# One 26 by 26 gram per sample on TensorE's column quarters, in place of one 52 by 52 gram per two samples on its halves

### What does this kernel compute?

```python
combined = concatenate([dense[:, None, :], embeddings], axis=1)      # 2048 x 27 x 128
inter = einsum('bfd,bgd->bfg', combined, combined)                   # a gram per sample
z = concatenate([dense, inter[:, iu, ju]], axis=1)                   # iu, ju: the pairs f < g
h = concatenate([z, dense], axis=1)                                  # 607 columns
h = maximum(h @ W_top1 + b_top1, 0)                                  # 512
h = maximum(h @ W_top2 + b_top2, 0)                                  # 256
y = h @ W_top3                                                       # 1
```

### What does the change do?

A gram is now one sample's: 26 columns of ET stand still and 26 stream, and the four samples of a group of four go to the four quarters of 32 columns. A fill is 64 such grams in one bank of PSUM, where it was 16 of two samples, so a duo has 4 fills for 8. No unwanted blocks arise; ScalarE copies a whole fill to S by itself, and VectorE's masked copy is gone. ET lies as sample by feature, and a copy to it writes up to four neighbouring features of each sample. A gram step stands behind a lookup step in the list where it stood ahead of one, and the weights are awaited one half earlier.

```diff
--- before.py
+++ after.py
@@ -22,10 +22,9 @@
     NG, NS = len(gathered), len(small)
     F = 1 + NG + NS
 
-    PAIR = 2
-    M = PAIR * (F - 1)
-    LANE = P // 2
-    MT = LANE + M
+    M = F - 1
+    LANE = P // GROUP
+    MT = P - LANE + M
     H1, H2 = W1_dense.shape[-1], W2.shape[-1]
     M1, M2 = H1 // P, H2 // P
     PARTS = M1 + M2 + 1
@@ -33,7 +32,7 @@
     TILES = 2 * DUOS
     T_GROUPS = TILES * NG // 4
     SLOTS = 5
-    G_SIZE = 8
+    G_SIZE = 16
     G_FILLS = DUO // GROUP // G_SIZE
     TILE_J = P // GROUP
     DUO_J = DUO // GROUP
@@ -111,7 +110,7 @@
         if h == TILES:
 
             rest = parts(DUOS - 2)[M1:]
-            return (rest[:1] + grams[:2] + rest[1:2] + grams[2:] + rest[2:] + columns(DUOS - 1) +
+            return (rest[:1] + grams[:1] + rest[1:2] + grams[1:] + rest[2:] + columns(DUOS - 1) +
                     splits(DUOS - 1) + parts(DUOS - 1))
         turns = turns_of(h)
 
@@ -121,7 +120,7 @@
         hots = hots[:CHUNKS // 2] if late else hots[CHUNKS // 2:]
         steps = []
         for i in range(TILE_FILLS):
-            steps += grams[i:i + 1] + hots[i:i + 1]
+            steps += hots[i:i + 1] + grams[i:i + 1]
 
         left = hots[TILE_FILLS:]
         if late:
@@ -182,7 +181,7 @@
             return [sem(f"{name}{i}") for i in range(n)]
 
         E = sb("E", [P, SLOTS, 4, D], f32)
-        ET = sb("ET", [P, ET_RING, TILE_J, 2, F, PAIR], f32)
+        ET = sb("ET", [P, ET_RING, P, F], f32)
         tab_hi = sb("tab_hi", [P, sum(TABLE_K), D], f32r)
         tab_lo = sb("tab_lo", [P, sum(TABLE_K), D], f32r)
         one_hot = sb("one_hot", [P, RING, CHUNK_K, DUO], f32r)
...
@@ -400,10 +398,10 @@
                 wait_count(pe, G_out[g % 2], g // 2)
                 for a in range(G_SIZE):
                     j = i % TILE_FILLS * G_SIZE + a
-                    for q in range(GROUP // PAIR):
-                        two = ET[:, tile % ET_RING, j, q].rearrange("p f s -> p (f s)")
-                        gram = nc.tensor.matmul(psG[g % 2][q * LANE:q * LANE + M, a * M:(a + 1) * M],
-                                                two[:, 0:M], two[:, PAIR:], start=True, stop=True)
+                    for s in range(GROUP):
+                        one = ET[:, tile % ET_RING, j * GROUP + s]
+                        gram = nc.tensor.matmul(psG[g % 2][s * LANE:s * LANE + M, a * M:(a + 1) * M],
+                                                one[:, 0:M], one[:, 1:F], start=True, stop=True)
                 gram.then_inc(G_full[g % 2], 1)
 
             def turn_columns(d, b):
@@ -465,7 +463,7 @@
             for h in HALVES:
                 if h == 1:
                     pe.wait_ge(G_cleared, 2)
-                if h == 4:
+                if h == 3:
                     pe.wait_ge(weights_in, 16 * 4)
                     pe.wait_ge(w1d_ready, 1)
                     pe.wait_ge(w1_lo_ready, 1)
@@ -483,9 +481,6 @@
                     elif step[0] == "part":
                         perceptron_part(*step[1:])
 
-        def gram_samples(g, q):
-            return psG[g % 2][0:MT, 0:G_SIZE * M].rearrange("p (a f s) -> p f a s", a=G_SIZE, s=PAIR)[:, :, :, q]
-
         def gram_rows(d, i):
             return S[0:MT, :, d % 2, i * G_SIZE:(i + 1) * G_SIZE]
 
@@ -500,8 +495,8 @@
                 n, high, base = len(block), block[-1], block_base[block]
                 at = block[0] - COLUMNS[b][0]
                 turned = bank[0:DUO_J, at * P:(at + n) * P].rearrange(
-                    "p (c h f s) -> p h s f c", c=n, h=2, s=PAIR)[:, :, :, 0:high]
-                rows = U[0:DUO_J, :, base:base + n * high].rearrange("p (h s) (f c) -> p h s f c", h=2, c=n)
+                    "p (c s f) -> p s f c", c=n, s=GROUP)[:, :, 0:high]
+                rows = U[0:DUO_J, :, base:base + n * high].rearrange("p s (f c) -> p s f c", c=n)
                 copied = nc.scalar.copy(rows, turned) if eng is nc.scalar else nc.vector.tensor_copy(rows, turned)
             copied.then_inc(emptied, 1)
 
@@ -534,7 +529,7 @@
                 nc.scalar.copy(w1p_hi[:, :, :], raw_w1p).then_inc(w1_hi_ready, 1)
 
             def features(tile, f, n):
-                return ET[:, tile % ET_RING].rearrange("p j h f s -> p f j h s")[:, f:f + n]
+                return ET[:, tile % ET_RING, :, f:f + n]
 
             def empty_gathered(n):
                 bank, emptied = wait_full(act, ("T", n))
@@ -545,16 +540,14 @@
                     i, many = places[0], len(places)
                     copied = nc.scalar.copy(
                         features(tile, 1 + feature_and_tile(n, i)[0], many),
-                        bank[:, i * P:(i + many) * P].rearrange(
-                            "p (f j h s) -> p f j h s", f=many, h=2, s=PAIR))
+                        bank[:, i * P:(i + many) * P].rearrange("p (f n) -> p n f", f=many))
                 copied.then_inc(emptied, 1)
 
             def place_dense(d):
                 act.wait_ge(dense_in[d % 2], 16 * (d // 2 + 1))
                 for half in range(2):
-                    placed = nc.scalar.copy(ET[:, (2 * d + half) % ET_RING, :, :, 0],
-                                            dense[:, d % 2, half * P:(half + 1) * P].rearrange(
-                                                "p (j h s) -> p j h s", h=2, s=PAIR))
+                    placed = nc.scalar.copy(ET[:, (2 * d + half) % ET_RING, :, 0],
+                                            dense[:, d % 2, half * P:(half + 1) * P])
                 placed.then_inc(dense_out, 1)
 
             def empty_hot(d, c):
@@ -565,14 +558,15 @@
                 for half in range(2):
                     copied = nc.scalar.copy(
                         features(2 * d + half, 1 + NG + first, many),
-                        psB[bank][:, 0:many * DUO].rearrange(
-                            "p (f t j h s) -> p t f j h s", f=many, t=2, h=2, s=PAIR)[:, half])
+                        psB[bank][:, 0:many * DUO].rearrange("p (f t n) -> p t n f", f=many, t=2)[:, half])
                 copied.then_inc(bank_out[bank], 1)
 
-            def empty_gram_first(d, i):
+            def empty_gram(d, i):
                 g = gram_number(d, i)
                 act.wait_ge(G_full[g % 2], g // 2 + 1)
-                nc.scalar.copy(gram_rows(d, i), gram_samples(g, 0)).then_inc(G_first[g % 2], 1)
+                nc.scalar.copy(gram_rows(d, i),
+                               psG[g % 2][0:MT, 0:G_SIZE * M].rearrange("p (a f) -> p f a", a=G_SIZE)
+                               ).then_inc(G_out[g % 2], 1)
 
             def round_pairs(d, kp):
                 wait_full(act, ("split", d, kp))
...
@@ -648,12 +642,6 @@
                 nc.vector.tensor_tensor(w1p_lo[:, :, :], raw_w1p, w1p_hi[:, :, :].bitcast(f32),
                                         ALU.subtract).then_inc(w1_lo_ready, 1)
 
-            def empty_gram(d, i):
-                g = gram_number(d, i)
-                dve.wait_ge(G_first[g % 2], g // 2 + 1)
-                mine = second[0:MT, :].bitcast(i32).unsqueeze(2).to_broadcast([MT, F - 1, G_SIZE])
-                nc.vector.copy_predicated(gram_rows(d, i), mine, gram_samples(g, 1)).then_inc(G_out[g % 2], 1)
-
             def split_pairs(d, kp):
                 dve.wait_ge(Zp_hi_ready, KP * d + kp + 1)
                 split = nc.vector.tensor_tensor(Zp_lo[:, kp, :], pairs_as_rows(d, kp),
...
```

More of the change, by code:

```diff
@@ L192, in dlrm_program @@
         ident = sb("ident", [P, P], f32)
-        second = sb("second", [P, 1], f32)
         S = sb("S", [P, F - 1, 2, DUO_J], f32)
@@ L212, in dlrm_program @@
         psG = [pb(f"psG{i}", [P, 512], f32) for i in range(2)]
-        raw_ET = ET[:, ET_RING - 1].rearrange("p j h f s -> p (j h f s)")
+        raw_ET = ET[:, ET_RING - 1].rearrange("p n f -> p (n f)")
         raw_S, raw_w2 = S[:, :, :, :].rearrange("p f a j -> p (f a j)"), w2[:, :, :].rearrange("p k n -> p (k n)")
@@ L240, in dlrm_program @@
         zeroed, ident_ready, row_id_ready = sem("zeroed"), sem("ident_ready"), sem("row_id_ready")
-        row_int_ready, second_ready = sem("row_int_ready"), sem("second_ready")
+        row_int_ready = sem("row_int_ready")
         hi_ready, lo_ready = sem("hi_ready"), sem("lo_ready")
@@ L246, in dlrm_program @@
         bank_full, bank_out = sems("bank_full", BANKS), sems("bank_out", BANKS)
-        G_full, G_first, G_out = sems("G_full", 2), sems("G_first", 2), sems("G_out", 2)
+        G_full, G_out = sems("G_full", 2), sems("G_out", 2)
         G_cleared = sem("G_cleared")
@@ L612, in _ @@
                     elif step[0] == "gram":
-                        empty_gram_first(step[1], step[2])
+                        empty_gram(step[1], step[2])
                     elif step[0] == "C" and on_scalar(step[2]):
@@ L664, in _ @@
                 nc.vector.memset(psum[:, :], 0.0).then_inc(G_cleared, 1)
[L665 to L668, removed]
             dve.wait_ge(row_int_ready, len(K_KINDS))
@@ L687, in _ @@
                             built_tables += 1
```

(2 more changed lines are left out.)

### What does the profiler show before the change?

How to read it: one execution, slowest core, us unless ns; L and a number is a source line. 1 busy time by engine, 2 the same in 40 slices (tenths; PEclk the granted TensorE clock), 3 DMA queues, 4 the chain that set the end, 5 groups by cost and what they waited for, 6 DMA issues and landing times.

```text
span 382.7 us, 9964 instructions
## 1 busy us (share of the span) xinstructions
PE 361.3 (94%) x4320; PEld 331.1 (87%) x4320; DVE 244.7 (64%) x303; ACT 135.3 (35%) x347; POOL 263.5 (69%) x280
## 2 busy tenths in 40 slices
PE   0868889989999999999999999999999999999997
PEld 0857779979999999899998999989998999989886
DVE  3889969775756757586665766577574866633231
ACT  2246334433234333243233422353333432334231
POOL 5778777777777777777777777777777777773000
DMA  7998853342233332343234232333323432221000
GB/s 159 233 243 212 235 162 82 97 106 79 69 97 91 85 81 65 98 121 82 70 81 107 85 81 67 98 92 85 82 74 87 111 79 68 59 63 34 15 2 0
DMA packets 20132, 36.73 MB, mean 96 GB/s; under 512 B 6157, under 2 KB 9877, under 8 KB 20090
## 3 DMA queue, kind: packets, MB, share of 16 engines
q0 software_dynamic: 8704, 17.84, 18.7%
q1 hardware_dynamic: 5338, 9.08, 9.7%
q10 hardware_dynamic: 6048, 9.18, 8.9%
HBM read 36.07 MB, written 0.01 MB: 94 GB/s over the span
## 4 chain that ended last, share of the span: by engine, by line
PE 85%; POOL 9%; issue 3%; DMA 2%; ACT 0%; DVE 0%; POOLq 0%
PE psB L379 34%; PE psG L405 14%; PE psB L448 9%; POOL E L304 9%; PE psB L363 8%; PE psB L455 7%; PE psB L415 5%; PE psB L443 4%; PE psB L429 2%; PE psB L460 2%; DMA E<-tbl,gidx 2%; DMA gidx<-gather_idx 0%; ACT ET L546 0%; DVE U L505 0%; DVE h L523 0%
## 5 line engine op out<-in xcount | busy, mean ns | idle before, releaser
L304 POOL DMA_INDIRECT E<-tbl,gidx x272 | 262.6, 966 | 84.4 <-issue 82.3
L635 DVE TENSOR_TENSOR one_hot<-oidx,psR 125x1024 fp32r<-125x1024 int32 (+1 forms) x152 | 178.6, 1191 | 84.7 <-PE psB L379 80.4
L379 PE MATMUL psB<-one_hot,tab_hi 125*128 125x256 f32 x592 | 108.9, 306 | 12.8 <-ACT tab_hi L530 10.7
L379 PE MATMUL psB<-one_hot,tab_lo 125*128 125x256 f32 x592 | 97.3, 286 | 2.9 <-DVE tab_lo L640 2.6
L379 PEld LDWEIGHTS psB<-one_hot,tab_hi 125*128 125x128 f32 x592 | 82.1, 193 | 18.2 <-issue 10.1
L379 PEld LDWEIGHTS psB<-one_hot,tab_lo 125*128 125x128 f32 x592 | 82.4, 192 | 4.6 <-DVE tab_lo L640 4.6
L405 PE MATMUL psG<-ET 128*52 128x52 f32 x2048 | 62.0, 214 | 1.0 <-issue 1.0
L405 PEld LDWEIGHTS psG<-ET 128*52 128x52 f32 x2048 | 54.4, 128 | 9.4 <-issue 3.6
L546 ACT COPY ET<-psB 128x512 f32<-128x512 f32 (+3 forms) x80 | 44.6, 574 | 46.8 <-PE psB L363 46.8
L575 ACT COPY S<-psG 116x208 f32<-116x208 f32 x64 | 21.3, 332 | 71.3 <-PE psG L405 65.5
L363 PE MATMUL psB<-ident,E 128*128 128x128 f32 x272 | 41.9, 276 | 1.5 <-DMA E<-tbl,gidx 1.5
(11 more groups left out here) (38 smaller groups left out, 148.0 us busy)
## 6 DMA issues: line engine op xcount, KB each, us to landing
oidx<-hot_idx ACTq DMA_DIRECT2D x28, 256.0 KB
E<-tbl,gidx POOLq DMA_INDIRECT x272
ET<-tbl SPq DMA_DIRECT2D x3, 448.0 KB
oidx<-hot_idx SPq DMA_DIRECT2D x4, 256.0 KB
dense<-dense_pairs SPq DMA_DIRECT2D x8, 128.0 KB, 2.3
ZH<-tbl SPq DMA_DIRECT2D x2, 448.0 KB
S<-tbl SPq DMA_DIRECT2D x2, 448.0 KB
oidx<-hot_idx ACTq DMA_DIRECT2D x7, 128.0 KB
```

The lines of the kernel that those rows point to most:

```text
L304: nc.gpsimd.indirect_dma_start(E[:, n % SLOTS, i, :], None, gathered[feature_and_tile(n, i)[0]], bass.IndirectOffsetOnAxis(ap=gidx[:, 4 * ...
L379: product = nc.tensor.matmul(bank[:, t % 2 * DUO:(t % 2 + 1) * DUO], tab[0:ROWS_P, TABLE_BASE[t] + k0 + i, :], one_hot[0:ROWS_P, m % RING, ...
L635: nc.vector.tensor_tensor(one_hot[0:ROWS_P, m % RING, 0:many], ids, rows, ALU.is_equal).then_inc(hot_full[m % RING], 1)
```

### How long did it take before?

| | before |
|---|---|
| median of 3 runs (lowest to highest) | 387.45 us (386.78 to 389.71) |
| profiled execution: time, span | 384.47 us, 382.7 us |
| granted TensorE clock over the span | 1.0 |
| busy: TensorE, VectorE, ScalarE, GpSimd | 361.3, 244.7, 135.3, 263.5 us |
| gram passes (line 405): count, busy | 2048, 62.0 us |
| ScalarE's copies of grams (line 575): count, busy | 64, 21.3 us |
| VectorE's copies of grams (line 655): count, busy | 64, 25.1 us |
| ScalarE's copies to ET (lines 546 and 566): count, busy | 160, 70.1 us |

### What did the forecast say?

TensorE was taken to bound the kernel, busy 94% of the span with 85% of the chain. Grams +7.2 us, fewer fills -3.8 and longer transposes +1.1 gave +4.5 us: 392 us, range 370 to 404.

### Faster or slower?

Change in run time: +2.6%.

| | before | after |
|---|---|---|
| median (lowest to highest), runs side by side | 389.28 us (386.73 to 391.31), 10 runs | 400.75 us (395.28 to 404.03), 10 runs |
| ratio, 95% interval | | 1.026 (1.021 to 1.032): slower |
| profiled execution: time, span | 384.47, 382.7 us | 399.96, 398.1 us |
| granted TensorE clock over the span | 1.0 | 0.991 |
| gram passes: count, busy | 2048, 62.0 us | 4096, 52.1 us |

The account below looks back on a forecast made before the run.

Parts of the forecast that it names:

- program order lets only two passes overlap: Gram fills: a gram's second pass runs beside the next gram's first, no more; quarters bring no further overlap than halves.
- 28.3 ns was forecast: Time per single-sample gram of two 26-column passes: 27 ns by the overlap rule, taken as 28.3 for short passes.
- a loss of 7.2 us: Grams on TensorE: 2048 at 28.3 ns in place of 1024 at 49.6 ns, +7.2 us.
- the sum: Grams +7.2 us, 32 fewer fills -3.8 us, longer transposes of S +1.1 us; together +4.5 us.
- The opposite danger: Gram passes on TensorE: an issue limit near today's 24.8 ns a pass would bring the kernel to some 435 us.
- 32 fills fewer give 3.8 us: TensorE's chain: a fill stands for 0.91 us, 0.12 above its 16 grams; 32 fewer give -3.8 us.
- the transposes of S grow by 1.1 us: Transposes of S on TensorE: 116 to 122 columns, 208 x 6 x 0.86 ns, +1.1 us.
- The copies on ScalarE and VectorE: VectorE's removed predicated copies and ScalarE's changed copies: beside the chain, both about 0% of it.
- The other outcome that the prediction named: Gram fills: four quarters run four passes at once, 4096 at 7 ns, 29 us for 51; kernel about 362 us.

### Why the prediction came out as it did

The change made the kernel slower: 400.75 us against 389.28 in runs side by side, a ratio of 1.026, where 1.2% slower was forecast (392 us, within 370 to 404). The direction was right; the reason given for it was wrong. Two large errors cancelled, so that the forecast came near is luck.

**The main cause of the measured outcome.** TensorE's instructions don't arrive in time for a fill of 64 single-sample grams. Each gram is two passes and two weight loads, so a fill is 256 instructions, as many as one 16 KB piece holds, and the array could work it off in 1.08 us. Fifteen gaps of together 21.0 us open where a piece of instructions ends, and close 1.2 to 1.6 us behind the arrival of the next; before the change there was no such gap. In twelve of them the queue that brings the pieces had been idle: the piece started 5.3 to 16.9 us behind the one before it. It started late, 2.2 to 3.0 us ahead of the pass that waited for it, and never more than 287 instructions ahead, which a fill works off in some 1.2 us. The fills took 63.8 us from first to last start of a pass instead of the 34.6 us (32 x 1.08) that the array needs: 29.2 us lost, 17.6 in 13 long stalls and the rest in gaps of under 0.4 us and a slower pace. The 3.4 us that are left of the 21.0 lie beside fills.

That the supply makes the long stalls, and not the passes, is shown by where they open and by three runs. With the same passes in fills of half the size between lookups the fills took 48.7 us and the stalls at the ends of pieces were 11.3 us (392.25 us for the kernel). With the same fills in another order of steps it was 58.4 and 10.5 us (395.33 us for the kernel). With every other gram left out, so that TensorE has as many instructions as before, it was 23.1 and 1.8 us, nearly all at the unstalled pace. What decides when a piece starts wasn't tried, and what makes the gaps of under 0.4 us, which with the slower pace cost 11.6 us, stays open: all but one of them lie away from the ends of pieces.

The Trainium skill ("Runtime: NRT & Kernel Launch", section "Instruction fetch mechanics") states that instructions are refilled in 16 KiB blocks of 256 by a DMA queue of the sequencer's own, and that this is hidden behind the rate at which instructions are dispatched. The trace agrees on the block (16 more packets for 4096 more instructions) and not on the hiding: 21.0 us of stalls end behind a block's arrival.

**That program order lets only two passes overlap, so that quarters bring nothing beyond halves: wrong.** This is the step that failed. It was read from 24.8 ns a pass on halves, where a 52-column pass alone needs some 45 ns. Both "two neighbours in program order" and "as many passes as there are column groups" give that number with two groups, and the prediction took the first without a row that tells them apart. The unstalled fills after run at 8.5 ns a pass, 17 ns a gram, where 28.3 ns was forecast; with the same passes put on two of the quarters they run at 13.4 ns (either way a group takes a pass every 27 to 28 ns: 2 x 13.4, and 4 x 7 at the head of a fill). So the array's share of the grams fell from 49.3 to 34.6 us, 14.7 us saved, where a loss of 7.2 us was in the sum. The Trainium skill ("TensorE: Matmul & The Clock Gate", section "Part 3: Packing small matmuls — row/col tiling") describes small matmuls on different tiles as running concurrently, with starts about 4 ns apart; the trace shows starts 7 ns apart at the head of a fill, and agrees on the concurrency.

**The opposite danger, an issue limit near 24.8 ns a pass and some 435 us: half right.** A limit on instructions is what made the kernel slower, but not as a fixed price per pass: 8.5 ns where instructions are at hand, 15.6 ns on the mean (63.8 us / 4096), and up to 3.3 us in one gap. The counts that could have warned of it were in the page before: 34 pieces, 0.56 MB of instructions, to which the change adds 16.

**That 32 fills fewer give 3.8 us: right in kind, too small.** The time from the last start ahead of a fill to the first start behind it, with the fill itself, went from 72.8 to 75.0 us, for 14.5 us more inside. So the ways in and out fell by 12.3 us, from 23.5 to 11.2; about 3.5 us of that is no gain but ordinary steps of 0.12 us (an estimate: 29 stretches fewer, at the step of a lookup pass).

**That the transposes of S grow by 1.1 us: right in size.** In a row of twelve they went from 100 to 105 ns each, 1.0 us for 208.

**What the sum lacked.** With two gram steps per half the list of steps mixes otherwise: the first transpose of U now directly follows the last transposes of S, seven times for two, and waits for their copies, 5.7 us for 1.8. That is 3.9 us of the 15.4 us between the two spans. With fills of half the size, in the old order of steps, it was 1.9 us. The clock was left out too: in the profiled run after the change it stood at half for 6.8 us, which costs 3.4 us at most.

**The copies on ScalarE and VectorE: rightly left out.** ScalarE's copies to ET went from 70.1 to 79.4 us in total, VectorE's 25.1 us vanished, and both engines still wait for TensorE.

**The bound behind the gain.** The other outcome that the prediction named, 362 us with all four quarters at work, was most likely not to be had even with instructions at hand. With half of the grams left out the span was still 375.0 us (one execution), and 48% of the chain was GpSimd's gathers. The last of them starts at 347.6 us there, as in the kernel before (347.7), and 27 us of work stand behind it.

### What carries over to other kernels?

Count instructions as well as columns: cutting a matmul into twice as many of half the size can raise the array's pace and still lose, when a burst works off its instructions before the next piece of them has come; look at the bytes of the instruction queue and at "issue" idle time in the middle of a group that has nothing to wait for. If such a burst is needed, spread it among long instructions, and look again at the order of the steps around it. Before counting on a saving on the busiest engine, read when the second busiest would be done by itself.

### What did the runs show of the hardware that was not expected?

- TensorE's instructions came in 16 KB packets of 256, each 0.9 to 2.1 us long, with starts never under 3.3 us apart in any of the five kernels with gram passes on quarters. In all five, starved passes stopped at the same place of a piece (192 or 193 as the remainder of the count by 256) and resumed 1.2 to 1.6 us behind a packet's end.
- Passes on four column quarters started 7 ns apart at the head of a fill and 8.5 ns apart over an unstalled one; on two of the quarters 13.4 ns.
- The clock fell behind some of the stalls. The granted clock was 1.0 over the whole span of the profiled run before. After, it stood at 0.5 (1.2 for 2.4 GHz) in two stretches, and each of them followed a stalled fill (2.77 us at 311.6, 2.31 us at 360.1). It didn't fall behind the longest stall (3.34 us at 47.3), and in other runs of the kernel before its mean was as low as 0.982, so that the stalls brought it down isn't shown. Windows of the changed kernel: length, busy time of PE, PEld, DVE, ACT, POOL, granted clock, DMA share, GB/s.

```profile
315.00:319.50 4.50, 3.83 (x143) 3.41 (x141) 1.22 (x1) 0.90 (x3) 0.95 (x1) 0.62 0.15 36
363.00:367.00 4.00, 4.00 (x20) 3.82 (x20) 0.00 (x0) 1.62 (x3) 0.00 (x0) 0.57 0.01 4
```
